# A binary 3x3 convolution on eight cores: top sums finished in PSUM, one TensorE hop for the group statistics

## The chip, the cores and the metric

The kernel runs on the 8 cores of one Trainium2 chip. Each core takes 4 of the 32 images and all the weights; the cores don't talk to each other. The metric is the device time in microseconds of the slowest core; lower is better.

## The reference

```python
N, C, H, W = (32, 128, 56, 56); O, KH, KW = (128, 3, 3)

def _gn(v, G=32, eps=1e-05):                 # group norm, 4 channels to a group
    g = v.reshape(B_, G, C_ // G, H_, W_)
    m = jnp.mean(g, axis=(2, 3, 4), keepdims=True)
    s = jnp.var(g, axis=(2, 3, 4), keepdims=True)
    return ((g - m) / jnp.sqrt(s + eps)).reshape(v.shape)

def _L0_conv_ref(x, weight, bias0):
    ma = x + bias0
    ba = jnp.sign(ma)
    scaling = jnp.mean(jnp.abs(weight), axis=(1, 2, 3), keepdims=True)
    bw = jnp.sign(weight) * scaling
    return conv(ba, bw, stride 1, padding 1)

x = x + _L0_conv_ref(_gn(x), L0_conv_weight, L0_conv_bias0)
```

Only the sign of the normalised input goes into the convolution. So sign(x + offset) is enough, with offset = bias x std - mean of the group, where std is the root of the group's variance plus eps. The convolution sums +1 and -1, all integers of at most 1152, and each output channel is multiplied with one scale.

## The kernel before

An image has 128 channels, one per partition, and 56 x 56 pixels. Its top half (28 rows) and its bottom half are convolved at once. VectorE packs them into one number, packed = RADIX x bottom sign + top sign (`pack`, L433 to 439), and TensorE sums the packed numbers over 9 taps into PSUM (`conv`, L534 to 550). A bank holds one chunk, 7 rows x 56 = 392 columns, so an image has 4 chunks and 36 matmuls. The chunks of an image are grouped into pieces (`PIECES`, L47) of one or two chunks: two- and one-chunk pieces are worked on separately, and "(1, 2)" below means piece 2 of image 1. Seven banks hold sums in turn (`BANKS`), the eighth the small sums.

After a piece's sums, ScalarE divides by RADIX and adds a large number so that the low 16 bits of the result are the bottom sum (`round_sums`, L341). VectorE takes RADIX times the bottom from the sums and has the top sum (`take_top`, L441, which frees the bank). Both halves are then multiplied by the scale and added to the image, which stands in SBUF and is stored from there. This is divided by hand among three engines: VectorE does both in one instruction (`finish`, L449); or ScalarE multiplies (`scale_conv`, L348, the list `SCALED`) and GpSimd adds (`add_scaled`, L260); or GpSimd does both (`scale_and_add_top`, L265).

The statistics of a group take a longer way. VectorE reads an image with bn_stats as its four or five loads land (`stats`, L415) and joins them per channel (`aggregate`, L423). TensorE averages the means over the four channels of each group (`avg_mean`, L514), ScalarE squares each channel's distance from it (`square_dev`, L308), TensorE averages variances and squares (`avg_var`, L522), ScalarE copies the sum and adds eps (`copy_var`, L314), GpSimd takes the root with a power (`make_std`, L238), and ScalarE makes the offset (`make_offset`, L318). Then ScalarE makes signs, piece by piece (`make_signs`, L325).

The weights' signs are made by ScalarE (`sign_weights`, L301). The sums of the weights' magnitudes are made by GpSimd, a product and four adds (`sum_weights`, L242), then summed over partitions by a matmul.

There is no planner. Every engine has its instructions in an order written out by hand at the end of its block, and waits on semaphores in that order: SP stores at L204, GpSimd from L275, ScalarE from L356, VectorE from L458, TensorE from L552. An instruction that waits holds all that stand behind it on its engine. `warm_up` (L529) are matmuls with no use, ahead of the first convolution and on both sides of the first statistics.

## Time and profile before

| | us |
|---|---|
| time, median of 3 runs (lowest to highest) | 63.21 (63.06 to 63.26) |
| profiled execution: span of the slowest core, core 1 | 61.7 |
| spans of all cores | 58.5 to 61.7 |
| busy: VectorE / TensorE / GpSimd / ScalarE | 46.8 / 42.3 / 39.8 / 32.4 |
| idle TensorE that waited for a pack of VectorE, in the convolutions | 3.2 |

A span runs from a core's first instruction to its last. The profiled execution's time outside the span isn't in its page; against the median of the runs it is 1.5 us. In the traces PE is TensorE, DVE is VectorE, ACT is ScalarE, POOL is GpSimd and SP is SyncE, which issues the loads and stores. PEclk is the share of TensorE's full clock (2.4 GHz) that was granted.

### The profile page before, as it was taken

How to read it: one execution, taken by the hardware profiler on the slowest of the kernel's cores; microseconds unless marked ns; L12 is line 12 of the kernel's file. 1: busy time of each engine (PE TensorE's matmuls, PEld its weight loads, DVE VectorE, ACT ScalarE, POOL GpSimd, SP SyncE). 2: the span in 40 equal slices, each digit the busy share in tenths (PEclk: the TensorE clock that was granted, in tenths of full speed). 3: DMA queues.
4: the chain of work that ended last, by engine and by line, in shares of the span. 5: the costliest groups of instructions: out<-in, count | busy, mean ns of one | idle time of the engine just before them, and what ended most of it. 6: DMA issues, size and time to landing. Idle time of an engine off the chain costs nothing.

```text
span 61.7 us, 698 instructions; the slowest of 8 cores (58.5 to 61.7 us)
## 1 busy us (share of the span) xinstructions
PE 42.3 (68%) x218; PEld 39.6 (64%) x218; DVE 46.8 (76%) x63; ACT 32.4 (52%) x57; POOL 39.8 (64%) x55
## 2 busy tenths in 40 slices
PE   0069940016999999899989799999959929290000
PEld 0069920016999999899989598989939728270000
DVE  0000062980869999999999999988999999999940
ACT  2700000004799321889999997649999650707000
POOL 5890000000399994299999999999999998191400
PEclk9999999555555699999999999999999999999955
DMA  0675799999999999743123075054482556099883
GB/s 0 77 232 66 218 256 327 315 318 318 319 354 332 315 304 325 310 163 136 51 84 130 2 302 216 5 197 193 194 331 100 197 226 269 22 398 360 338 306 136
DMA packets 5909, 13.50 MB, mean 219 GB/s; under 512 B 784, under 2 KB 3088, under 8 KB 5904
## 3 DMA queue, kind: packets, MB, share of 16 engines
q1 hardware_dynamic: 5760, 13.44, 64.4%
q14 instruction: 3, 0.02, 0.2%
q8 instruction: 2, 0.03, 0.2%
q10 hardware_dynamic: 144, 0.00, 0.1%
HBM read 7.01 MB, written 6.42 MB: 218 GB/s over the span
## 4 chain that ended last, share of the span: by engine, by line
DVE 33%; POOL 24%; PE 18%; DMA 15%; ACT 3%; issue 2%; SPq 1%; ACTq 0%
DVE image L455 16%; DMA image<-x 15%; POOL image L257 14%; PE conv_ps L532 9%; DVE conv_top L445 7%; DVE packed L437 5%; PE conv_ps L546 5%; POOL conv_top L270 5%; DVE chunk_stats L419 4%; POOL std L240 4%; PE small_ps L525 2%; PE small_ps L519 1%; PE small_ps L526 1%; ACT dev_sq L311 1%; ACT rounded L345 1%
## 5 line engine op out<-in xcount | busy, mean ns | idle before, releaser
L546 PE MATMUL conv_ps<-packed,taps 128*128 128x392 f32 x144 | 29.2, 354 | 3.3 <-DVE packed L437 3.2
L546 PEld LDWEIGHTS conv_ps<-packed,taps 128*128 128x128 f32 x144 | 26.0, 190 | 4.8 <-DVE packed L437 4.8
L419 DVE BATCH_NORM_STATS2 chunk_stats<-image 128x6 f32<-128x448 f32 x28 | 15.6, 609 | 11.5 <-DMA image<-x 11.5
L257 POOL TENSOR_TENSOR image<-image,scaled 128x392 f32<-128x392 f32 (+1 forms) x9 | 13.6, 1529 | 2.9 <-ACT scaled L353 2.9
L437 DVE SCALAR_TENSOR_TENSOR packed<-sign 128x392 fp32r<-128x392 f16 (+3 forms) x11 | 12.5, 1132 | 0.5 <-ACT sign L332 0.5
L532 PE MATMUL conv_ps<-group_avg 128*128 128x128 f32 x48 | 10.2, 406 | 3.6 <-POOL minus_avg L228 3.6
L532 PEld LDWEIGHTS conv_ps<-group_avg 128*128 128x128 f32 x48 | 9.8, 314 | 3.6 <-POOL minus_avg L228 3.6
L240 POOL TENSOR_TENSOR std<-g_var,half 128x1 f32<-128x1 f32 x4 | 2.9, 736 | 13.3 <-ACT g_var L316 13.3
L345 ACT ACTIVATE rounded<-conv_ps 128x392 f32<-128x392 f32 (+1 forms) x11 | 7.1, 641 | 7.0 <-PE conv_ps L546 7.0
L455 DVE SCALAR_TENSOR_TENSOR image<-conv_top,scale,image 128x784 f32<-128x784 f32 (+1 forms) x6 | 9.2, 1536 | 0.1
L257 POOL TENSOR_TENSOR image<-image,conv_top 128x392 f32<-128x392 f32 (+1 forms) x5 | 8.2, 1636 | 0.3
L445 DVE SCALAR_TENSOR_TENSOR conv_top<-rounded,conv_ps 128x392 f32<-128x392 int16 (+1 forms) x11 | 7.9, 729 | 0.5 <-ACT rounded L345 0.5
L311 ACT ACTIVATE dev_sq<-small_ps,mean_var 128x1 f32<-128x1 f32 x4 | 1.0, 253 | 12.9 <-PE small_ps L519 12.9
L338 ACT ACTIVATE sign<-image,offset 128x784 f16<-128x784 f32 (+3 forms) x7 | 7.7, 1117 | 0.0
L332 ACT ACTIVATE sign<-image,offset 128x560 f16<-128x560 f32 (+3 forms) x8 | 6.6, 868 | 0.1
L353 ACT ACTIVATE scaled<-rounded,scale 128x392 f32<-128x392 int16 (+1 forms) x9 | 6.5, 731 | 0.1
L519 PEld LDWEIGHTS small_ps<-mean_var,minus_avg 128*128 128x128 f32 x8 | 1.5, 218 | 6.2 <-DVE mean_var L425 6.2
L519 PE MATMUL small_ps<-mean_var,minus_avg 128*128 128x1 f32 x8 | 1.5, 260 | 5.7 <-DVE mean_var L425 5.7
L270 POOL TENSOR_TENSOR conv_top<-conv_top,scale 128x392 f32<-128x392 f32 x4 | 4.9, 1237 | 0.0
L251 POOL TENSOR_TENSOR w_abs<-w_abs 128x128 f32<-128x128 f32 (+2 forms) x4 | 4.1, 1021 | 0.3
L244 POOL TENSOR_TENSOR w_abs<-w_raw,taps 128x1152 f32<-128x1152 f32 x1 | 2.6, 2633 | 0.3 <-ACT taps L305 0.3
L455 DVE SCALAR_TENSOR_TENSOR image<-rounded,scale,image 128x784 f32<-128x784 int16 x2 | 2.6, 1308 | 0.0
(31 smaller groups left out, 20.5 us busy)
## 6 DMA issues: line engine op xcount, KB each, us to landing
image<-x SPq DMA_DIRECT2D x11, 448.0 KB, 11.3
out<-image SPq DMA_DIRECT2D x10, 392.0 KB, 2.5
out<-image SPq DMA_DIRECT2D x12, 196.0 KB, 2.0
image<-x SPq DMA_DIRECT2D x6, 224.0 KB, 10.1
w_raw<-weight SPq DMA_DIRECT2D x1, 576.0 KB, 10.1
bias<-bias ACTq DMA_DIRECT2D x1, 0.5 KB, 7.6
```

The source lines that it names most:

```text
L257: nc.gpsimd.tensor_tensor(x_i, x_i, scaled_half(i, bottom, chunks), ALU.add).then_inc(out_ready[i, p, bottom], 1)
L270: nc.gpsimd.tensor_tensor(whole, whole, scale[:, :].unsqueeze(1).broadcast_to([O, end - first, CHUNK]), ALU.mult).then_inc(pool_scaled, 1)
L332: ins = nc.scalar.activation(sign[i][:, at:to, :], image_rows[i][:, at:to, :], ACT.Sign, bias=offset[i][:, :])
L338: ins = nc.scalar.activation(signs, pixels, ACT.Sign, bias=offset[i][:, :])
L345: nc.scalar.activation(rounded[i][:, first:end, :], conv_ps[:, banks(i, (first, end)), 0:CHUNK], ACT.Copy, scale=1.0 / RADIX, bias=ROUND). ...
L353: nc.scalar.activation(scaled_half(i, bottom, chunks), whole, ACT.Copy, scale=scale[:, :]).then_inc(scaled_ready, 1)
L419: ins = nc.vector.bn_stats(chunk_stats[i][:, c, :], image[i][:, stats_pixels(i, (c, c + 1))])
L437: nc.vector.scalar_tensor_tensor(packed[i][:, first:end, 1:PW - 1], sign[i][:, first + HALF:end + HALF, :], float(RADIX), sign[i][:, first ...
L445: nc.vector.scalar_tensor_tensor(conv_top[i][:, first:end, :], conv_bottom(i, (first, end)), -float(RADIX), conv_ps[:, banks(i, (first, en ...
L455: nc.vector.scalar_tensor_tensor(x_i, whole, scale[:, :], x_i, ALU.mult, ALU.add).then_inc(out_ready[i, p, bottom], 1)
L532: nc.tensor.matmul(conv_ps[:, BANKS - 1, 0:C], group_avg[:, :], group_avg[:, :], start=True, stop=True)
L546: ins = nc.tensor.matmul(conv_ps[:, banks(i, (c, c + 1)).start, 0:CHUNK], taps[:, t, :], window, start=t == 0, stop=t == TAPS - 1, skip_gr ...
```

## The change

Each item is followed in the diff below.

- **Top sums.** After the rounding ScalarE makes a fp16 copy of the bottom sums (`bottom_to_fp16`). TensorE multiplies it with a diagonal matrix of -RADIX and adds that to the same bank (`take_bottom_off`), so that the bank holds the top sums; VectorE finishes the top half from PSUM in one instruction (`finish_top`), which frees the bank. `take_top`, `scale_conv` and the top parts of GpSimd are gone; the last piece keeps the old way (`finish_last`). RADIX is 4094, a number that fp16 holds.
- **Statistics.** VectorE spreads each channel's count, mean and variance over a row of four places (`spread_channels`), one TensorE hop collects them for a group (`gather`, a first matmul that adds eps and a second with the data), and VectorE joins them with bn_aggr (`group_stats`) and makes the offset (`make_offset`), after the power that stays on GpSimd.
- **Weights.** VectorE sums the magnitudes in one reduction.
- **Bottom halves.** GpSimd multiplies and adds (`finish_bottom`) for nine pieces, VectorE for the last two.
- **Orders.** All five are written anew, with six banks of sums in place of seven, other pieces for image 1, and fewer warm-up matmuls, which now wait for the third load of image 0.

```diff
-RADIX = 4095
+RADIX = 4094
-BANKS = 7
+BANKS = 6
+SMALL, WARM = 6, 7
-PIECES = [[(0, 1), (1, 2), (2, 4)], [(0, 1), (1, 3), (3, 4)], [(0, 2), (2, 4)], [(0, 2), (2, 3), (3, 4)]]
+PIECES = [[(0, 1), (1, 2), (2, 4)], [(0, 1), (1, 2), (2, 4)], [(0, 2), (2, 4)], [(0, 2), (2, 3), (3, 4)]]
-WARM_UP = 12
+WARM_UP = (6, 6)
+STORES = [(0, 0, 1), (0, 0, 0), (0, 1, 1), (0, 1, 0), (0, 2, 0), (0, 2, 1), (1, 0, 1), (1, 0, 0), (1, 1, 1), (1, 1, 0),
+          (1, 2, 0), (1, 2, 1), (2, 0, 0), (2, 0, 1), (2, 1, 0), (2, 1, 1), (3, 0, 0), (3, 0, 1), (3, 1, 1), (3, 1, 0),
+          (3, 2, 1), (3, 2, 0)]
...
 GpSimd
+            def finish_bottom(i, p):
+                nonlocal done
+                done += 1
+                pool.wait_ge(rounded_ready, NUMBER[i, p] + 1)
+                part = scaled[i][:, slice(*PIECES[i][p]), :]
+                nc.gpsimd.tensor_scalar(part, conv_bottom(i, p), scale[:, :], None, ALU.mult).then_inc(scaled_ready, 1)
+                pool.wait_ge(scaled_ready, done)
+                nc.gpsimd.tensor_tensor(pixels(i, p, 1), pixels(i, p, 1), part, ALU.add).then_inc(out_ready[i, p, 1], 1)
             make_std(0)
             make_std(1)
             pool.wait_ge(scale_ready, 1)
+            finish_bottom(0, 0)
+            finish_bottom(0, 1)
+            finish_bottom(0, 2)
             make_std(2)
+            finish_bottom(1, 0)
+            finish_bottom(1, 1)
             make_std(3)
+            finish_bottom(1, 2)
+            finish_bottom(2, 0)
+            finish_bottom(2, 1)
+            finish_bottom(3, 0)
...
 ScalarE
+            def bottom_to_fp16(i, p):
+                chunks = slice(*PIECES[i][p])
+                act.wait_ge(rounded_ready, NUMBER[i, p] + 1)
+                nc.scalar.activation(bottom16[i][:, chunks, :], rounded[i][:, chunks, :], ACT.Copy,
+                                     bias=-ROUND).then_inc(bottom16_ready, 1)
             sign_weights(0)
             sign_weights(1)
+            make_signs(0, 0)
             sign_weights(2)
             make_signs(0, 1)
             make_signs(0, 2)
             round_sums(0, 0)
+            bottom_to_fp16(0, 0)
             round_sums(0, 1)
+            bottom_to_fp16(0, 1)
             make_signs(1, 0)
             make_signs(1, 1)
             round_sums(0, 2)
+            bottom_to_fp16(0, 2)
+            make_signs(1, 2)
             round_sums(1, 0)
+            bottom_to_fp16(1, 0)
+            round_sums(1, 1)
+            bottom_to_fp16(1, 1)
             make_signs(2, 0)
+            round_sums(1, 2)
+            bottom_to_fp16(1, 2)
             make_signs(2, 1)
             make_signs(3, 0)
             round_sums(2, 0)
+            bottom_to_fp16(2, 0)
+            make_signs(3, 1)
+            make_signs(3, 2)
             round_sums(2, 1)
+            bottom_to_fp16(2, 1)
             round_sums(3, 0)
+            bottom_to_fp16(3, 0)
             round_sums(3, 1)
+            bottom_to_fp16(3, 1)
             round_sums(3, 2)
...
 VectorE
+            def spread_channels(i):
+                dve.wait_ge(chunk_stats_ready, i + 1)
+                nc.vector.bn_aggr(channel[i][:, 1:3], chunk_stats[i][:, :, :].rearrange("c n s -> c (n s)"))\
+                    .then_inc(channel_ready, 1)
+                dve.wait_ge(channel_ready, i + 1)
+                nc.vector.tensor_tensor(spread[i][:, :, :], place[:, :].unsqueeze(2).broadcast_to([C, GROUP_CH, 3]),
+                                        channel[i][:, :].unsqueeze(1).broadcast_to([C, GROUP_CH, 3]),
+                                        ALU.mult).then_inc(spread_ready, 1)
+            def group_stats(i):
+                dve.wait_ge(gathered_ready, i + 1)
+                nc.vector.bn_aggr(group[i][:, :], gathered[i]).then_inc(group_ready, 1)
+            def finish_top(i, p):
+                dve.wait_ge(tops_in_psum, NUMBER[i, p] + 1)
+                nc.vector.scalar_tensor_tensor(pixels(i, p, 0), sums(i, p), scale[:, :], pixels(i, p, 0),
+                                               ALU.mult, ALU.add).then_inc(out_ready[i, p, 0], 1)
 (the order, from image 1 on)
             stats(1, 0)
             pack(0, 0)
+            pack(0, 1)
             stats(1, 1)
+            pack(0, 2)
             stats(1, 2)
             stats(1, 3)
+            spread_channels(1)
+            group_stats(1)
+            sum_weights()
+            make_offset(1)
             stats(2, 0)
+            make_scale()
+            pack(1, 0)
+            pack(1, 1)
+            finish_top(0, 0)
+            finish_top(0, 1)
+            pack(1, 2)
             stats(2, 1)
             stats(2, 2)
             stats(2, 3)
+            spread_channels(2)
+            finish_top(0, 2)
+            group_stats(2)
             stats(3, 0)
+            make_offset(2)
             stats(3, 1)
+            finish_top(1, 0)
+            pack(2, 0)
+            finish_top(1, 1)
+            pack(2, 1)
             stats(3, 2)
             stats(3, 3)
+            spread_channels(3)
+            group_stats(3)
+            finish_top(1, 2)
+            make_offset(3)
+            finish_top(2, 0)
             pack(3, 0)
             pack(3, 1)
             pack(3, 2)
+            finish_top(2, 1)
+            finish_top(3, 0)
+            finish_bottom(3, 1)
+            finish_top(3, 1)
+            finish_last()
...
 TensorE
+            def take_bottom_off(i, p):
+                pe.wait_ge(bottom16_ready, NUMBER[i, p] + 1)
+                for c in range(*PIECES[i][p]):
+                    ins = nc.tensor.matmul(psum[:, banks(i, (c, c + 1)).start, 0:CHUNK], minus_radix[:, :],
+                                           bottom16[i][:, c, :], start=False, stop=True, skip_group_check=True)
+                ins.then_inc(tops_in_psum, 1)
+            warm_up(WARM_UP[0])
+            gather(0)
+            warm_up(WARM_UP[1])
             conv(0, 0)
             conv(0, 1)
+            take_bottom_off(0, 0)
+            conv(0, 2, {2: lambda: gather(1), 5: lambda: take_bottom_off(0, 1)})
+            sum_scale()
             conv(1, 0)
+            conv(1, 1, {8: lambda: take_bottom_off(0, 2)})
+            conv(1, 2, {2: lambda: take_bottom_off(1, 0), 6: lambda: take_bottom_off(1, 1)})
+            gather(2)
+            conv(2, 0, {5: lambda: take_bottom_off(1, 2)})
+            conv(2, 1, {1: lambda: gather(3), 6: lambda: take_bottom_off(2, 0)})
+            conv(3, 0, {6: lambda: take_bottom_off(2, 1)})
             conv(3, 1)
+            take_bottom_off(3, 0)
+            conv(3, 2, {6: lambda: take_bottom_off(3, 1)})
```

In `conv(i, p, after)` the number in `after` is the tap behind which the named step stands. In the orders a line with + is new at its place; calls that were there before are shown without a sign, and removed ones are left out.

## Rows read from the trace of the kernel before

**Rows 1.** The page: its first lines, the chain by line, one instruction group.
```profile
span 61.7 us, 698 instructions; the slowest of 8 cores (58.5 to 61.7 us)
...
PE 42.3 (68%) x218; PEld 39.6 (64%) x218; DVE 46.8 (76%) x63; ACT 32.4 (52%) x57; POOL 39.8 (64%) x55
...
DVE image L455 16%; DMA image<-x 15%; POOL image L257 14%; PE conv_ps L532 9%; DVE conv_top L445 7%; DVE packed L437 5%; PE conv_ps L546 5%; POOL conv_top L270 5%; DVE chunk_stats L419 4%; POOL std L240 4%; PE small_ps L525 2%; PE small_ps L519 1%; PE small_ps L526 1%; ACT dev_sq L311 1%; ACT rounded L345 1%
...
L419 DVE BATCH_NORM_STATS2 chunk_stats<-image 128x6 f32<-128x448 f32 x28 | 15.6, 609 | 11.5 <-DMA image<-x 11.5
```

**Rows 2.** Instructions in order of time: start, duration (us), engine, line, [idle before].
```profile
13.29 0.34 DVE L425 BATCH_NORM_AGGREGATE mean_var<-chunk_stats 128x2 f32<-128x42 f32 x1
...
13.69 0.59 PE L519 MATMUL small_ps<-mean_var,minus_avg 128*128 128x1 f32 x2 [5.33 <-DVE mean_var L425]
...
16.05 0.56 POOL L240 TENSOR_TENSOR std<-g_var,half 128x1 f32<-128x1 f32 x1 [11.35 <-ACT g_var L316]
...
17.12 1.32 ACT L332 ACTIVATE sign<-image,offset 128x560 f16<-128x560 f32 x2
...
18.48 1.64 DVE L437 SCALAR_TENSOR_TENSOR packed<-sign 128x504 fp32r<-128x504 f16 x1 [0.49 <-ACT sign L332]
...
20.75 3.71 PE L546 MATMUL conv_ps<-packed,taps 128*128 128x392 f32 x18
```

**Rows 3.** The same view, GpSimd's sum of the weights.
```profile
16.94 2.63 POOL L244 TENSOR_TENSOR w_abs<-w_raw,taps 128x1152 f32<-128x1152 f32 x1 [0.33 <-ACT taps L305]
...
19.65 4.32 POOL L251 TENSOR_TENSOR w_abs<-w_abs 128x512 f32<-128x512 f32 x4
```

**Rows 4.** The same view, VectorE from image 2's statistics to the end.
```profile
27.92 0.33 DVE L425 BATCH_NORM_AGGREGATE mean_var<-chunk_stats 128x2 f32<-128x42 f32 x1
...
28.23 0.69 DVE L437 SCALAR_TENSOR_TENSOR packed<-sign 128x504 fp32r<-128x504 f16 x1
...
43.95 1.72 DVE L437 SCALAR_TENSOR_TENSOR packed<-sign 128x896 fp32r<-128x896 f16 x1
...
45.60 0.96 DVE L445 SCALAR_TENSOR_TENSOR conv_top<-rounded,conv_ps 128x784 f32<-128x784 int16 x1
...
58.76 0.63 DVE L455 SCALAR_TENSOR_TENSOR image<-conv_top,scale,image 128x392 f32<-128x392 f32 x1
```

**Rows 5.** The same view, GpSimd in the middle of the run.
```profile
27.38 0.84 POOL L270 TENSOR_TENSOR conv_top<-conv_top,scale 128x392 f32<-128x392 f32 x1
...
36.93 1.69 POOL L270 TENSOR_TENSOR conv_top<-conv_top,scale 128x392 f32<-128x392 f32 x1
...
40.95 2.25 POOL L257 TENSOR_TENSOR image<-image,conv_top 128x784 f32<-128x784 f32 x1
```

**Rows 6.** The same view, ScalarE in the middle and at the end.
```profile
33.89 1.96 ACT L332 ACTIVATE sign<-image,offset 128x952 f16<-128x952 f32 x2
...
38.84 0.95 ACT L353 ACTIVATE conv_top<-conv_top,scale 128x784 f32<-128x784 f32 x1 [0.70 <-DVE conv_top L445]
...
45.74 0.81 ACT L345 ACTIVATE rounded<-conv_ps 128x784 f32<-128x784 f32 x1
...
55.59 0.50 ACT L345 ACTIVATE rounded<-conv_ps 128x392 f32<-128x392 f32 x1 [1.88 <-PE conv_ps L546]
```

**Rows 7.** The same view, TensorE's convolutions of images 1 to 3.
```profile
35.66 1.88 PE L546 MATMUL conv_ps<-packed,taps 128*128 128x392 f32 x9
...
37.98 7.11 PE L546 MATMUL conv_ps<-packed,taps 128*128 128x392 f32 x36
...
53.63 1.93 PE L546 MATMUL conv_ps<-packed,taps 128*128 128x392 f32 x9 [1.11 <-DVE packed L437]
```

**Rows 8.** Stretches of core 1: busy time (count) per engine, granted clock, DMA share, GB/s.
```profile
8.00:11.00 3.00, 0.36 (x4) 0.16 (x2) 1.63 (x3) 0.00 (x0) 0.00 (x0) 0.97 0.98 291
...
11.00:13.70 2.70, 0.01 (x1) 0.01 (x1) 2.60 (x6) 0.00 (x0) 0.00 (x0) 0.50 1.04 320
...
21.00:22.00 1.00, 1.00 (x7) 1.00 (x7) 1.00 (x3) 0.00 (x0) 0.92 (x2) 0.97 0.97 265
```

345 lines of the change are left out of this document (115 added, 230 removed).

## The prediction

> **What bounds the kernel now.** I read the page first: VectorE is the busiest engine, 46.8 of 61.7 us, TensorE has 42.3, and the chain that ended last spends most on VectorE and GpSimd, with L455, L257 and L445 ahead [rows 1]. Then the slowest core's instructions in order of time, engine by engine. The reader is to see there that the image-3 matmuls stand apart (the last piece starts at 53.63 after an idle TensorE, and ScalarE rounds it at 55.59) because their packs come late, and that VectorE adds the last sum at 58.76 + 0.63 = 59.4 [rows 4, 6, 7]. From there to the end of the span are 2.3 us, the last store. All sums are made on core 1, the slowest of eight (58.5 to 61.7 us) [rows 1]. Its span is 61.7 us, the median of the timed runs 63.2, so 1.5 us lie outside the span; I add them at the end.
>
> **Start of image 0.** Before: aggregate done at 13.63, then PE, ACT, PE, ACT, POOL, ACT, and the first signs at 17.12: 3.5 us [rows 2]. After: spread 0.13, a PE pair 0.59, a bn_aggr of 12 values (that of 42 took 0.34; I take 0.20, bounds 0.1 and 0.34), POOL's power 0.56, the offset on VectorE 0.13, and five hops of about 0.07, as between 13.63 and 13.69: 1.96 us, so signs at 15.6. No row has spread or offset; they are the smallest elementwise operations, bounds 0.06 and 0.34. Signs 1.32, then pack(0,0): it took 1.64 us while GpSimd worked on w_abs and 0.69 later [rows 2 to 4]; now GpSimd is idle. conv(0,0) starts at 17.7, not 20.75. The second warm-up, half as long, ends before that. VectorE waits in this chain, but most of its 11.5 us of waiting for loads lies there anyway [rows 1]. Lead: 3.0 us. If the first warm-up, which now waits for the third load, ends late, up to 1 us of it goes.
>
> **Weights.** GpSimd loses 6.9 us (a product and four adds) [rows 3]. VectorE gains a reduction of 1152 values: from 0.61 us for bn_stats of 448 [rows 1] I take 1.3 (bounds 0.6 and 2.6; strided reading is in no row). It stands between group_stats(1) and make_offset(1), so ScalarE, idle by then, waits for it.
>
> **Images 0 and 1.** By durations of rows in the queues' order (signs about 1.1 ns a value, rounds 0.5 or 0.8, a pack 0.69 for 504 values, so 0.6 for one chunk and 1.0 to 1.2 for two, stats 0.55 to 0.61, 18 matmuls 3.58 [rows 1, 4, 6, 7]): stats(1) done 22.4, spread 22.95, gather(1) waits 0.1 in conv(0,2), group_stats 23.5, reduction 24.85, offset(1) 25.0, conv(1,0) at 27.1. The signs of (1,2) are queued on ScalarE behind round and fp16 of (0,2) (0.8 + 0.95): done 30.3; pack(1,2) 31.3. conv(1,2) is 3.58 plus two taken-off bottoms. A fp16 matmul of 392 columns is in no trace; the f32r one has 0.20 and I take that, bounds 0.1 and 0.35. conv(1,2) ends at 35.4; before at 37.5 [rows 7]. The seventh bank is gone, but each conv's bank is free long before it starts (finish_top(0,1) at 29.4 for (1,2), finish_top(0,2) at 35.4 for (2,0)). Lead: 2 us.
>
> **The first new wait.** This step decides. Before, aggregate(2) stood at 27.92 [rows 4], the statistics were an image ahead, and the signs of (2,0) were made at 33.89 [rows 6], long before conv(1,2) ended. After, stats(2,1) to (2,3) are queued behind pack(1,2), which waits for ScalarE until 30.3; five of 0.55 are done at 34.0, spread at 34.5, and gather(2) stands on TensorE behind all of conv(1,2). So after 35.4: gather 0.35, group_stats 0.25, GpSimd's power 0.6, stats(3,0) ahead of the offset on VectorE (0.5 more), offset 0.15, signs 1.96, pack(2,0) 1.0 alone and up to 1.7 beside GpSimd [rows 4]: conv(2,0) at 40.6, before at 37.98 [rows 7]. TensorE stands 4.9 us; the lead of 2 is now a lag of 2.6. On ScalarE round(1,2) is queued behind signs(2,0) too.
>
> **The clock.** The warm-up of before left TensorE 0.36 us of work after 8 us; the granted clock was 0.97 on average in 8 to 11 us and 0.50 in 11 to 13.7, so it fell about 2.5 us after the work. Work began again at 13.69, and the full 2.4 GHz were back at 21 [rows 2, 8]. A stand of 4.9 us is longer than those 2.5, so conv(2,0) should run at 1.2 GHz. 20 matmuls of 392 columns: 0.20 each at the full clock; at the lower no row has one, bounds 0.20 and 0.40; 392 columns at 1.2 GHz are 0.33. If all run so, 20 x 0.13 = 2.6 are lost, 1.5 if the clock comes back on the way. I take 2.2. The Trainium skill ("TensorE: Matmul & The Clock Gate", section "HAM oscillation — how this bites in real kernels") says that a long pause between bursts puts the clock back to half and the next burst starts cold: with it the sum is 70.0, without it 67.8. The trace's first pause agrees (0.97, then 0.50).
>
> **The second new wait.** conv(2,0) ends at 40.6 + 4.0 + 2.2 = 46.8. Four matmuls 0.8, gather(3) 0.3: 47.9. Between gather(3) (after tap 1 of conv(2,1)) and take_bottom_off(2,0) (after tap 6) TensorE has 2.0 us of matmuls. On the other side stand group_stats 0.25, finish_top(1,2) 0.95 ahead of make_offset(3) (it covers the power), offset 0.15, signs(3,0) 1.96, and only behind them on ScalarE round(2,0) 0.81 and bottom_to_fp16(2,0). The last is in no row; the round's 0.81 and the scaled copy's 0.95 bound it [rows 6], I take 0.95. Sum 5.1: 53.0, so TensorE stands 3 us more. Take off 0.4: 53.4. On VectorE finish_top(2,0) is queued ahead of pack(3,0); it reads PSUM like L445, 0.96 [rows 4], then the pack, 1.0 to 1.7: 55.7, while TensorE has 0.8 us of work left. conv(3,0) 4.0: 59.7. conv(3,1) with two taken-off matmuls 2.2, conv(3,2) 2.0: 63.9. Their rounds and copies come in time.
>
> **The tail.** Round 0.50 and a hop [rows 6], conv_top 0.55 (between half of L445's 0.96 and L455's 0.63), bottom 0.6, top 0.63 [rows 4]: 66.2. With 2.3 for the store: span 68.5. With 1.5 outside: **70.0 us**, 11% above 63.2.
>
> **What is saved off the path.** VectorE: L445's work goes on as finish_top at the same price, eight L455 become three (0.63 for a single chunk); the new small ones cost 2.3 and the reduction 1.3. I put it at 6 us less, but they become idle time, spent waiting for ScalarE and TensorE. ScalarE swaps ten scaled copies for ten fp16 copies, even. GpSimd swaps 14 adds, 4 products and the weights for 9 product-and-add pairs (14 chunks). Loads don't move; SP's stores wait for their halves in the new order, each with room behind the one before.
>
> **Rivals.**
> (a) The clock stays up: all terms the same less 2.2: 67.8.
> (b) It falls again in the second stand (3 us, 1.2 of work, 1.3 idle), and conv(3,0) and part of (3,1) run at 1.2 GHz: 20 x 0.13 = 2.6, 72.6. For it: the time is that of the slowest of eight cores. Against it: a wait of 1.1 us did nothing [rows 7], and a pause this broken is not in the trace.
> (c) GpSimd decides. make_std(3) at 48.8 holds four two-chunk bottoms, which then run back to back: product 1.7 (0.84 a chunk) + add 2.25 [rows 5] = 3.95 each, done at 64.6, hidden before 66.2. From 4.3 each on it decides; at 4.7 (a single chunk's product took 1.69 where VectorE disturbed it) done at 67.6, then four more stores at 0.35 each on SP's queue: 69.0 + 2.3 + 1.5 = 72.8. The Trainium skill ("GPSIMD Engine Reference", section "4.1 Engine selection") has GpSimd's one-input operations at about line rate and two-input ones twice as slow; by it a product would take half of that and (c) falls away. No row has a one-input product.
> (d) The other side, faster: VectorE's relief decides. If the signs of (2,0) and (3,0) came early, VectorE would end at 59.4 - 6 = 53.4, TensorE at 17.7 + 159 matmuls at 0.2 + gathers 1.5 = 51, + 2.3 for the rounds of the end; with some stalls the span is 58 and the time 59.5. It decides only if offset(3) is ready 3 us before conv(2,0) ends; the place of gather(3), after tap 1 of conv(2,1), excludes that, and even with group_stats, offsets and hops at nothing the two stands shrink by only 1.5 of 8 us.
>
> **Chances.** My forecast 0.42, (a) 0.22, (b) 0.22, (c) 0.08, (d) 0.06. The low end is (a) less 1.5 for cheaper small steps, 66.3; the high end (b) or (c) plus 0.5 for dearer reduction and packs, 73.2; (d) is left out. A measurement tells about 0.3% from no change. Faster 0.05, same 0.02, slower 0.93.
>
> **What would show it.** Signs of image 0 at 15.6 and conv(0,0) at 17.7; conv(1,2) ending at 35.4; TensorE idle near 5 us before conv(2,0) and 3 us inside conv(2,1); granted clock 0.5 in conv(2,0); VectorE near 41 us busy, idle behind ScalarE. The prediction is wrong if the signs of image 2 begin before conv(1,2) ends, or if take_bottom_off(2,0) doesn't wait.

## The result, and the profile after

The changed kernel took 75.85 us (median of 4 runs, 75.43 to 76.96) against 63.14 (63.04 to 63.26): a ratio of 1.2013, 95% interval 1.1947 to 1.2079. It is slower, as forecast, but by 12.7 us and not 6.9: 75.85 lies above the range of 66.3 to 73.2. The profiled execution took 75.59, its span is 73.9, so 1.7 us lie outside it; the span was forecast as 68.5, and the question is where 5.4 us come from. Some executions of any kernel here fall into a second, slower state, so medians below are of all runs while ratios and their intervals, by which runs are compared, are of the undisturbed ones alone, and where no ratio is given only one run was undisturbed and its time stands in brackets.

The page, as far as it answers to [rows 1]:

```profile
span 73.9 us, 657 instructions; the slowest of 8 cores (69.5 to 73.9 us)
...
PE 44.2 (60%) x201; PEld 40.0 (54%) x201; DVE 44.8 (61%) x72; ACT 30.2 (41%) x41; POOL 37.7 (51%) x58
...
PEclk9999999999999996599999855589995556999996
...
DVE 32%; PE 25%; ACT 20%; DMA 12%; issue 4%; SPq 1%; DVEq 1%; POOL 1%
...
L506 PE MATMUL psum<-packed,taps 128*128 128x392 f32 x144 | 37.1, 417 | 9.6 <-DVE packed L384 9.6
```

No engine is busier than 61% of the span. The row PEclk has three dips while TensorE works (the 6 at its end lies behind the last matmul); the forecast had one. The matmuls took 417 ns each on average, and TensorE waited 9.6 us for packs, against 3.2 before.

TensorE of core 1 in order of time (start, duration, line, [idle before]), answering to [rows 7]:

```profile
17.64 3.58 PE L506 MATMUL psum<-packed,taps 128*128 128x392 f32 x18 [1.78 <-DVE packed L384]
...
28.18 5.07 PE L506 MATMUL psum<-packed,taps 128*128 128x392 f32 x18 [2.14 <-DVE packed L384]
...
37.25 0.37 PE L481 MATMUL psum<-spread,same_group 128*128 128x12 f32 x2
42.44 4.29 PE L506 MATMUL psum<-packed,taps 128*128 128x392 f32 x12 [4.82 <-DVE packed L384]
...
49.81 0.37 PE L481 MATMUL psum<-spread,same_group 128*128 128x12 f32 x2
...
55.18 0.57 PE L492 MATMUL psum<-bottom,minus_radix 128*128 128x392 f16 x2 [3.06 <-ACT bottom L296]
...
57.88 4.78 PE L506 MATMUL psum<-packed,taps 128*128 128x392 f32 x14 [0.82 <-DVE packed L384]
...
67.22 0.68 PE L506 MATMUL psum<-packed,taps 128*128 128x392 f32 x2
```

The two waits of the forecast stand there at about their forecast lengths, 4.82 us before conv(2,0) (4.9) and 3.06 before take_bottom_off(2,0) (3). But the same 18 matmuls took 3.58 us in conv(0,0) and 5.07 in conv(1,0), and conv(3,0) was slow as well. The stretches of core 1 (PE busy and count, PEld, DVE, ACT, POOL, granted clock, DMA share, GB/s) show why:

```profile
28.00:30.00 2.00, 1.82 (x6) 1.82 (x7) 1.67 (x4) 1.97 (x3) 1.92 (x3) 0.55 0.05 12
...
44.00:46.00 2.00, 2.00 (x8) 2.00 (x7) 1.99 (x4) 0.00 (x0) 0.00 (x0) 0.50 0.55 201
...
58.00:60.00 2.00, 2.00 (x6) 2.00 (x7) 2.00 (x2) 0.81 (x1) 2.00 (x2) 0.50 0.35 135
...
62.00:64.00 2.00, 2.00 (x12) 1.74 (x11) 0.96 (x1) 0.23 (x1) 1.92 (x2) 0.92 0.00 0
```

At 0.50 TensorE has 1.2 GHz of 2.4: three convolutions began there. VectorE, in what the forecast priced ([rows 4] of before):

```profile
23.44 2.17 DVE L374 TENSOR_REDUCE w_sum<-w_raw 128x128 f32<-128x1152 f32 x1
25.52 0.27 DVE L369 TENSOR_SCALAR offset<-std,bias,group 128x1 f32<-128x1 f32 x1
...
30.92 1.75 DVE L384 SCALAR_TENSOR_TENSOR packed<-sign 128x784 fp32r<-128x784 f16 x1 [1.25 <-ACT sign L285]
...
35.72 1.04 DVE L357 TENSOR_TENSOR spread<-place,channel 128x12 f32<-128x12 f32 x1
...
67.04 2.25 DVE L395 SCALAR_TENSOR_TENSOR image<-rounded,scale,image 128x392 f32<-128x392 int16 x1
...
70.77 0.61 DVE L405 SCALAR_TENSOR_TENSOR image<-conv_top,scale,image 128x392 f32<-128x392 f32 x1
```

And GpSimd, whose adds answer to those of [rows 5]:

```profile
27.00 1.27 POOL L242 TENSOR_SCALAR scaled<-rounded,scale 128x392 f32<-128x392 int16 x1 [2.85 <-DVE scale L379]
...
30.82 1.02 POOL L244 TENSOR_TENSOR image<-image,scaled 128x392 f32<-128x392 f32 x1
...
34.86 1.87 POOL L244 TENSOR_TENSOR image<-image,scaled 128x784 f32<-128x784 f32 x1
...
50.52 0.57 POOL L248 TENSOR_TENSOR std<-group,half 128x1 f32<-128x1 f32 x1 [7.26 <-DVE group L363]
51.07 2.25 POOL L242 TENSOR_SCALAR scaled<-rounded,scale 128x784 f32<-128x784 int16 x1
...
64.70 2.25 POOL L242 TENSOR_SCALAR scaled<-rounded,scale 128x784 f32<-128x784 int16 x1 [0.28 <-ACT rounded L290]
67.03 1.84 POOL L244 TENSOR_TENSOR image<-image,scaled 128x784 f32<-128x784 f32 x1
```

Read the last two views together. A spread takes 0.17 us elsewhere; the one at 35.72 took 1.04, until 36.76, and the GpSimd add beside it ended at 36.73. The pack of (1,2) at 30.92 took 1.75 where the pack of the same size of image 2 took 0.98; the add beside it ended at 31.84. A bottom of one chunk takes 0.61; the one at 67.04 ended at 69.29, and the add beside it at 68.87. The instruction of VectorE waited for the end of the add.

What ended the span? Core 5, whose span is 73.3, has the last instructions of VectorE and of GpSimd further apart:

```profile
66.02 0.62 DVE L395 SCALAR_TENSOR_TENSOR image<-rounded,scale,image 128x392 f32<-128x392 int16 x1
...
68.69 0.62 DVE L405 SCALAR_TENSOR_TENSOR image<-conv_top,scale,image 128x392 f32<-128x392 f32 x1
```
```profile
66.22 2.12 POOL L244 TENSOR_TENSOR image<-image,scaled 128x784 f32<-128x784 f32 x1
```

There the bottom wasn't held, VectorE ended at 69.3, and the span still ended 5.0 us after GpSimd's last add (68.34). On all eight cores the span ends 4.9 to 5.2 us after that add, but anything from 2.4 to 4.2 after VectorE's last instruction. The add makes the bottom of (3,0), and four halves stand behind it in SP's list of stores. On core 1 both ways lead to about the same end: 68.87 + 5.0, and 71.38 + 2.5. From make_std(3) to this add GpSimd works without a pause on six of the eight cores; on core 1 it waits 0.28 us for the sums of conv(3,0), on core 4 1.05.

How the 5.4 us come together on core 1 by GpSimd's way, measured less forecast:

| | forecast | measured | adds |
|---|---|---|---|
| conv(0,0) starts | 17.7 | 17.64 | -0.1 |
| conv(1,0) starts | 27.1 | 28.18 | 1.1 (reduction 2.17 for 1.3) |
| conv(2,0) starts | 40.6 | 42.44 | 0.8 (pack(1,2) and the spread held by GpSimd's adds, 0.8 and 0.9, partly covered) |
| make_std(3) ends | 48.8 | 51.09 | 0.5 (the forecast fall of the clock took 2.6 and not 2.2) |
| GpSimd's last add ends | 64.6 | 68.87 | 2.0 (four pairs at 4.45 each for 3.95, with the wait of 0.28) |
| span ends | 68.5 | 73.9 | 1.1 (5.0 of stores behind that add for 3.9) |

TensorE's way was late as well: conv(3,0) started at 57.88 for 55.7, with a fall of the clock that was not forecast, and TensorE ended at 67.9 for 63.9. But by GpSimd's way this fall reaches the end of core 1 only as that wait of 0.28 us.

The fall in conv(1,0) cost nothing. On cores 1, 4 and 6, where the 18 matmuls took 5.07 us, conv(2,0) starts 14.26 us after conv(1,0), on the other five, at 3.57 or 3.58, 14.23 or 14.24. The statistics of image 2 wait for VectorE: on core 1 finish_top(0,2), behind the held spread, ended at 37.7 and gather(2) on TensorE at 37.6.

### The profile page after: what moved, and what is told of

It is laid out like the page before. It is cut to its first block, busy times and chain, and to the rows that moved or that the text cites. A ratio compares the mean times of both kernels' runs of the same rounds, so it can differ in the third digit from the quotient of the medians.

```text
span 73.9 us, 657 instructions; the slowest of 8 cores (69.5 to 73.9 us)
## 1 busy us (share of the span) xinstructions
PE 44.2 (60%) x201; PEld 40.0 (54%) x201; DVE 44.8 (61%) x72; ACT 30.2 (41%) x41; POOL 37.7 (51%) x58
## 4 chain that ended last, share of the span: by engine, by line
DVE 32%; PE 25%; ACT 20%; DMA 12%; issue 4%; SPq 1%; DVEq 1%; POOL 1%
PE psum L506 17%; DMA image<-x 12%; ACT sign L279 9%; DVE chunk_stats L346 8%; DVE packed L384 7%; DVE image L390 6%; ACT sign L285 4%; PE psum L474 4%; DVE image L395 4%; ACT bottom L296 4%; ACT rounded L290 3%; PE psum L492 3%; DVE spread L357 2%; DVE offset L369 1%; PE psum L481 1%
## 5 line engine op out<-in xcount | busy, mean ns | idle before, releaser
L506 PE MATMUL psum<-packed,taps 128*128 128x392 f32 x144 | 37.1, 417 | 9.6 <-DVE packed L384 9.6
L506 PEld LDWEIGHTS psum<-packed,taps 128*128 128x128 f32 x144 | 32.3, 234 | 10.9 <-DVE packed L384 10.4
L242 POOL TENSOR_SCALAR scaled<-rounded,scale 128x784 f32<-128x784 int16 (+1 forms) x9 | 17.7, 1971 | 3.1 <-DVE scale L379 2.8
L244 POOL TENSOR_TENSOR image<-image,scaled 128x784 f32<-128x784 f32 (+1 forms) x9 | 13.6, 1516 | 0.7
L390 DVE SCALAR_TENSOR_TENSOR image<-psum,scale,image 128x392 f32<-128x392 f32 (+1 forms) x10 | 8.1, 817 | 8.9 <-PE psum L492 8.9
L474 PE MATMUL psum<-same_group 128*128 128x128 f32 x24 | 4.7, 368 | 10.6 <-DMA image<-x 10.6
L290 ACT ACTIVATE rounded<-psum 128x392 f32<-128x392 f32 (+1 forms) x11 | 7.0, 641 | 9.0 <-PE psum L506 9.0
L285 ACT ACTIVATE sign<-image,offset 128x784 f16<-128x784 f32 (+2 forms) x7 | 7.6, 1106 | 0.0
L296 ACT ACTIVATE bottom<-rounded 128x392 f16<-128x392 f32 (+1 forms) x10 | 6.9, 694 | 0.3
L492 PE MATMUL psum<-bottom,minus_radix 128*128 128x392 f16 x15 | 4.7, 368 | 3.2 <-ACT bottom L296 3.2
## 6 DMA issues: line engine op xcount, KB each, us to landing
image<-x SPq DMA_DIRECT2D x11, 448.0 KB, 12.7
```

Source lines behind the costliest of these rows:

```text
L242: nc.gpsimd.tensor_scalar(part, conv_bottom(i, p), scale[:, :], None, ALU.mult).then_inc(scaled_ready, 1)
L244: nc.gpsimd.tensor_tensor(pixels(i, p, 1), pixels(i, p, 1), part, ALU.add).then_inc(out_ready[i, p, 1], 1)
L285: ins = nc.scalar.activation(signs, values, ACT.Sign, bias=offset[i][:, :])
L290: nc.scalar.activation(rounded[i][:, slice(*PIECES[i][p]), :], sums(i, p), ACT.Copy, scale=1.0 / RADIX, bias=ROUND).then_inc(rounded_ready, 1)
L296: nc.scalar.activation(bottom16[i][:, chunks, :], rounded[i][:, chunks, :], ACT.Copy, bias=-ROUND).then_inc(bottom16_ready, 1)
L390: nc.vector.scalar_tensor_tensor(pixels(i, p, 0), sums(i, p), scale[:, :], pixels(i, p, 0), ALU.mult, ALU.add).then_inc(out_ready[i, p, 0], 1)
```

## The experiments

Each run was compared with the kernel before on the same chip (63.16 to 63.35 us). Parts 1 to 4 take one suspect each, part 5 has the new statistics alone, part 6 all orders anew. Diffs are against the changed kernel unless the text says otherwise.

**1. The clock.** Useless matmuls go into TensorE's stands, so that it does not rest before conv(1,0), conv(2,0), take_bottom_off(2,0) and conv(3,0).

```diff
+            warm_up(8)
             conv(1, 0)
...
             gather(2)
+            warm_up(21)
             conv(2, 0, {5: lambda: take_bottom_off(1, 2)})
-            conv(2, 1, {1: lambda: gather(3), 6: lambda: take_bottom_off(2, 0)})
+            conv(2, 1, {1: lambda: gather(3), 6: lambda: (warm_up(12), take_bottom_off(2, 0))})
+            warm_up(4)
             conv(3, 0, {6: lambda: take_bottom_off(2, 1)})
```

A first version had 6, 15, 9 and 2.

> The changed kernel with useless matmuls in TensorE's four stands (6 before conv(1,0), 15 before conv(2,0), 9 ahead of take_bottom_off(2,0), 2 before conv(3,0)). Theory 1 (the two new waits make the chain, and the clock that falls in the stands adds to it): granted clock at 1.0 through, conv(2,0) and its two taken-off matmuls take 4.0 instead of 6.5 us and conv(3,0) 4.0 instead of 5.9; the stand before conv(1,0) gives nothing back, because VectorE sets the next offset. Time 75.6 - 4.4 = 71.2. The waits themselves stay (4.8 and 3.1 us, now filled). Theory 2 (the sums in PSUM cost by themselves: ScalarE's extra copy, fp16 matmuls, GpSimd's bottoms): no gain beyond 1 us, 75.

Measured 74.14 (73.07). The fillers were shorter than reckoned and left 1.74 us of rest before conv(2,0) on the slowest core, where 12 matmuls took 3.09 us. Hence the longer ones:

> The changed kernel with TensorE's four stands filled to their ends. In fill_stands one useless matmul took 0.24 us, not 0.30, so the stand before conv(1,0) was filled to two thirds, that before conv(2,0) for 3.6 of 5.3 us, that before take_bottom_off(2,0) for 2.2 of 3.2, and the clock fell once more. Here 8, 21, 12 and 4. If the clock is the missing part: granted clock 1.0 from conv(0,0) to the last conv, no convolution matmul above 0.21 us, conv(2,0) to gather(3) in 5.0 us instead of 7.3, time 71 to 71.5 (75.85 - 2.4 - 1.9), so the clock costs 4.5 us of the 12.7 and the waits the rest. If it is not: above 73.5.

Measured 73.90 (ratio 1.1575, 1.1487 to 1.1663). TensorE and VectorE of the slowest core, core 1:

```profile
42.57 2.47 PE L506 MATMUL psum<-packed,taps 128*128 128x392 f32 x12 [0.40 <-DVE packed L384]
...
55.36 2.85 PE L506 MATMUL psum<-packed,taps 128*128 128x392 f32 x14 [0.51 <-DVE packed L384]
...
62.78 0.68 PE L506 MATMUL psum<-packed,taps 128*128 128x392 f32 x2
```
```profile
64.50 1.99 DVE L395 SCALAR_TENSOR_TENSOR image<-rounded,scale,image 128x392 f32<-128x392 int16 x1
66.42 0.61 DVE L405 SCALAR_TENSOR_TENSOR image<-conv_top,scale,image 128x392 f32<-128x392 f32 x1
```

No fall is left: 4.29 us became 2.47, 4.78 became 2.85, and TensorE ended at 63.46 (62.78 + 0.68), 4.4 us earlier, from a start of conv(0,0) 0.1 later. Of that, conv(2,0) to gather(3) gives 2.6 and conv(3,0) 1.9; the stand before conv(1,0) gives nothing, conv(2,0) starts 14.24 us after conv(1,0) as before. But the span ends at 71.1, only 2.8 earlier, and the ratios (1.2013 and 1.1575) say 2.8 too. GpSimd, which worked without a pause from 48.6, ended its last add at 66.07, 2.8 earlier, and the span ends 5.0 after it; after 68 us nothing but stores moves, at 374 GB/s. make_std(3), which waits for the gather behind conv(2,0), ended 2.4 us earlier (48.64), and the wait of 0.28 is gone: these two are the gain. The clock is worth 4.4 us to TensorE and 2.8 to the time, nearly all of it the fall that the forecast had; no run filled one stand alone.

**2. GpSimd's products.** ScalarE scales the bottoms (`ACT.Copy` with the scale, behind the fp16 copies), GpSimd only adds.

```diff
-                nc.gpsimd.tensor_scalar(part, conv_bottom(i, p), scale[:, :], None, ALU.mult).then_inc(scaled_ready, 1)
+                nc.scalar.activation(scaled[i][:, slice(*PIECES[i][p]), :], conv_bottom(i, p), ACT.Copy,
+                                     scale=scale[:, :]).then_inc(scaled_ready, 1)
```

> The changed kernel with the bottom halves scaled by ScalarE (0.53 to 0.95 us each) and only added by GpSimd, whose product took 1.27 us a chunk. All other orders stay. Theory 1 (order of statistics makes the chain): GpSimd's product is not on the chain, but VectorE's two-input instructions beside it took longer (pack(1,2) 1.75, spread 1.04, the bottom of (3,1) 2.25); these come down to 1.0, 0.2 and about 1, so 2 us less, 73.5; the two stands stay. Rival (GpSimd's slow bottoms are the main cost of the change): 69 or less.

Measured 76.32 (1.1938, 1.1890 to 1.1986): no gain clear of the noise, the interval overlaps that of the changed kernel. conv(2,0) stood at 42.39 and take_bottom_off(2,0) waited 3.06 us as before; the products were not ahead of either wait. The adds only moved: pack(1,2) came down to 0.97 us, but the spread, expected at 0.2, took 1.66, and the packs of image 3 had adds beside them:

```profile
35.29 1.66 DVE L369 TENSOR_TENSOR spread<-place,channel 128x12 f32<-128x12 f32 x1
...
56.76 5.36 DVE L396 SCALAR_TENSOR_TENSOR packed<-sign 128x896 fp32r<-128x896 f16 x3
```

3.69 us for the three packs in the changed kernel, 5.36 here. The bottom of (3,1) wasn't held (0.62), and VectorE ended at 70.16, 1.2 earlier; the span, 74.2, still ended 5.0 after GpSimd's last add (69.21). Is the product dear because it reads every second 16-bit number? The next run lets it read the dense fp16 copy.

```diff
-                nc.gpsimd.tensor_scalar(part, conv_bottom(i, p), scale[:, :], None, ALU.mult).then_inc(scaled_ready, 1)
+                nc.gpsimd.tensor_scalar(part, bottom16[i][:, slice(*PIECES[i][p]), :], scale[:, :], None, ALU.mult)\
+                    .then_inc(scaled_ready, 1)
```

> The changed kernel with GpSimd's product reading the contiguous fp16 bottom instead of every second int16 word. It took 1.27 us for one chunk and 2.25 to 2.97 for two. If the strided int16 reading is what costs, one chunk takes about 0.5 and two 0.9 us; if it is the per-partition scale or the conversion, it stays at 1.27 and 2.25. By theory 1 GpSimd is not on the chain except through VectorE's last bottom (2.25 us beside a GpSimd add): the time stays within 1 us, 75.

Measured 76.41 (1.2066, 1.1986 to 1.2145), and the product is the same:

```profile
27.12 1.27 POOL L242 TENSOR_SCALAR scaled<-bottom,scale 128x392 f32<-128x392 f16 x1 [2.84 <-DVE scale L379]
```

Then both, the longer fillers and the scaling by ScalarE:

> The kernel after with the longer useless matmuls in TensorE's stands (8, 21, 12 and 4 of them, as in the run fill_more) and, on top of that, the bottoms scaled by ScalarE, so that GpSimd only adds. Theory one: the clock costs 4.4 us of TensorE's end, and GpSimd's late products and the bunched stores took 2 of them back; then the granted clock is 1.0, TensorE ends at about 63.5, GpSimd's last add is over by 66, VectorE ends near 66.5 and the time is 70 to 71. Theory two: GpSimd was not what held the tail of fill_more (a queue on ScalarE or VectorE was); then the time stays at 73 to 74 although TensorE ends at 63.5.

Measured 73.02 (1.1523, 1.1450 to 1.1595): by the ratios 0.3 us under the fillers alone, which is inside the intervals, and not 3. On core 6, with conv(0,0) at 18.00 and TensorE's end at 63.5, GpSimd ended at 64.94 and VectorE at 65.90, the span at 70.2. Its stretches after that (PE, PEld, DVE, ACT, POOL, granted clock, DMA share, GB/s):

```profile
66.00:68.00 2.00, 0.00 (x0) 0.00 (x0) 0.00 (x0) 0.00 (x0) 0.00 (x0) 0.96 1.02 377
68.00:70.00 2.00, 0.00 (x0) 0.00 (x0) 0.00 (x0) 0.00 (x0) 0.00 (x0) 0.50 0.49 184
```

No engine works, all 16 DMA engines do. In SP's list of stores bottom (3,0) stands ahead of four halves of 196 KB; it came at 64.94, and 392 + 4 x 196 KB at 377 GB/s are 3.2 us, with the landing some 5 by my estimate, 5.3 measured. So GpSimd's late bottom holds the end through the queue of stores, with or without its products. In all ten versions with this list of stores, the changed kernel among them, the span ends 4.9 to 5.6 us after GpSimd's last add on every core; in the two of part 6 in which VectorE makes this bottom and the list is reordered, it ends 2.3 to 2.8 us after VectorE. The order of the stores alone was not tried. The slowest core, 71.8, also had a cold conv(0,0) (18 matmuls in 5.52 us).

**3. The weights' sum.** First it goes back to GpSimd, behind the first pack:

> The changed kernel with the sum of the weights given back to GpSimd (product and four adds, after the first pack), where GpSimd is idle. It took 2.17 us on VectorE, between group_stats(1) and make_offset(1), where 1.3 was forecast. Theory 1: the offset of image 1 comes about 1.3 us earlier (the power is then what it waits for), conv(1,0) starts at 26.7 instead of 28.2, TensorE stands under 1 us there and the clock stays up in conv(1,0); everything behind moves by 1.3 to 1.6: 74.2. If VectorE's queue and not the chain sets the pace there, nothing is gained: 75.6.

Measured 75.24 (1.1904, 1.1818 to 1.1991): 0.7 us better by the ratios, but the intervals overlap. GpSimd's product of the weights, 18.28 to 20.94, held a pack of VectorE that takes 0.57 us elsewhere:

```profile
18.71 2.65 DVE L394 SCALAR_TENSOR_TENSOR packed<-sign 128x392 fp32r<-128x392 f16 x1 [0.57 <-ACT sign L300]
```

Then it goes to idle engines: ScalarE writes the magnitudes in fp16, nine small matmuls sum the taps.

```diff
+                nc.scalar.activation(w_abs[:, :], w_raw[:, :], ACT.Abs).then_inc(w_sum_ready, 1)
...
-            sum_weights()
...
-                nc.tensor.matmul(scale_ps, w_sum[:, :], ones[:, :], start=True, stop=True).then_inc(scale_in_psum, 1)
+                for t in range(TAPS):
+                    ins = nc.tensor.matmul(scale_ps, w_abs[:, t * O:(t + 1) * O], ones16[:, :], start=t == 0,
+                                           stop=t == TAPS - 1)
+                ins.then_inc(scale_in_psum, 1)
```

> The kernel after with the weights' magnitudes taken by ScalarE in fp16 and summed over the taps by nine small matmuls; VectorE has no reduction. Theory one: the reduction of 2.17 us stands on the chain between the group statistics and the offset of image 1; then that offset is ready at about 24.2 in place of 25.5, conv(1,0) starts at about 26.8 in place of 28.2, TensorE stands less than 1 us there and the clock does not fall, and the time is about 74.0 to 74.5. Theory two: VectorE's packs of image 1 come no earlier, since ScalarE's signs set them, and the clock falls all the same: the time stays at 75.8.

Measured 73.78 (1.1671, 1.1621 to 1.1720): 2.1 us less. Core 0 in order of time, VectorE's offset of image 1, then TensorE:

```profile
24.84 0.27 DVE L373 TENSOR_SCALAR offset<-std,bias,group 128x1 f32<-128x1 f32 x1 [0.74 <-POOL std L248]
```
```profile
26.20 0.38 PE L486 MATMUL psum<-ones,w_abs 128*128 128x1 f16 x9
27.42 3.58 PE L508 MATMUL psum<-packed,taps 128*128 128x392 f32 x18 [0.84 <-DVE packed L383]
```

The offset comes 0.95 us after the statistics (23.89), in the changed kernel 2.21 (23.31 to 25.52). The stand before conv(1,0) shrinks from 2.14 to 0.84, and the clock does not fall there on any core; in the changed kernel it fell there on 3 of 8 (cores 1, 4 and 6: 5.07, 5.08, 5.07 us for 18 matmuls, the others 3.57 or 3.58). The two later falls stay, on all cores. The gain isn't the clock, as that fall cost nothing. About 1.3 us lie ahead of conv(1,0), where the offset comes earlier; another 1.0 lie between conv(1,0) and conv(2,0) (13.29 us for 14.26), where the edit moved GpSimd's adds off two instructions of VectorE:

```profile
30.25 0.98 DVE L383 SCALAR_TENSOR_TENSOR packed<-sign 128x784 fp32r<-128x784 f16 x1 [0.95 <-ACT sign L285]
...
34.28 0.17 DVE L361 TENSOR_TENSOR spread<-place,channel 128x12 f32<-128x12 f32 x1
```

So the reduction cost by its length, and by where it put GpSimd's adds.

**4. The order of the statistics.** spread and gather of images 2 and 3 go an image ahead, as in the kernel before: the bn_stats of image 2 ahead of pack(1,2), gather(2) ahead of conv(1,2), gather(3) into conv(2,0), and GpSimd's powers ahead with them. TensorE's part of the diff:

```diff
-            conv(1, 2, {2: lambda: take_bottom_off(1, 0), 6: lambda: take_bottom_off(1, 1)})
             gather(2)
-            conv(2, 0, {5: lambda: take_bottom_off(1, 2)})
-            conv(2, 1, {1: lambda: gather(3), 6: lambda: take_bottom_off(2, 0)})
+            conv(1, 2, {2: lambda: take_bottom_off(1, 0), 6: lambda: take_bottom_off(1, 1)})
+            conv(2, 0, {4: lambda: gather(3), 5: lambda: take_bottom_off(1, 2)})
+            conv(2, 1, {6: lambda: take_bottom_off(2, 0)})
```

> The changed kernel with the statistics of images 2 and 3 an image ahead again on VectorE, gather(2) before conv(1,2), gather(3) inside conv(2,0), and the powers moved ahead on GpSimd; nothing else. Theory 1: conv(2,0) starts at about 38.5 instead of 42.4, TensorE no longer stands 4.8 and 3.1 us, the clock stays up from there, TensorE ends near 57; then GpSimd's bottoms, at 4.1 to 4.8 us for two chunks, end last at about 61.5 and the time is about 66. Theory 2: the time stays above 73.

Measured 72.51 (71.19): at 71.19 half of the gain that I expected. The wait before conv(2,0) fell from 4.82 to 1.90 us (its first 10 matmuls still took 3.04 us, for 2.1 at the full clock), TensorE ended at 60.5 and VectorE at 63.56. Then GpSimd was last, at 65.49, and the stores behind it ended at 70.8. One of its adds (37.46 to 39.31) held a pack that takes 1.1 alone, and its last add ended after VectorE; VectorE and GpSimd in order of time:

```profile
37.72 2.55 DVE L384 SCALAR_TENSOR_TENSOR packed<-sign 128x896 fp32r<-128x896 f16 x1
...
62.94 0.62 DVE L405 SCALAR_TENSOR_TENSOR image<-conv_top,scale,image 128x392 f32<-128x392 f32 x1
```
```profile
63.66 1.83 POOL L244 TENSOR_TENSOR image<-image,scaled 128x784 f32<-128x784 f32 x1
```

With this order the products are on the path, so ScalarE's scaling was added to it:

> stats_ahead with the bottom halves scaled by ScalarE. In stats_ahead GpSimd ended last (65.5 us) and pack(2,0) took 2.55 us beside its products. If order and GpSimd's product are the two causes: GpSimd ends before VectorE, pack(2,0) takes 1 to 1.3 us, TensorE ends near 58, the time is about 65 and still above before by 2 us, because offset(1) comes as late as in the changed kernel. If the sums in PSUM cost by themselves, it stays above 69.

Measured 67.00 (1.0463, 1.0420 to 1.0506). The edit that gave nothing in part 2 is worth about 5 us here (the ratio is 66.3 us against this chip's 63.35, for 71.19), though ScalarE does some of its scalings at other places in its queue. In part 4's first run GpSimd worked without a pause from 44.9 us to its end; here it waits twice for ScalarE, 2.8 and 3.8 us.

**5. The statistics' hop alone**, in the kernel before: spread, gather, group_stats and the offset on VectorE, each gather at avg_var's place.

> The kernel before with the new group statistics alone (spread on VectorE, one TensorE hop, group_stats and offset on VectorE), nothing else changed; the order of statistics stays an image ahead. The hop brings the first signs from 17.1 to 15.6 us. VectorE, which ends the kernel before, gets about 0.8 us per image more. Theory 1 (VectorE bound in before, chain short enough there): within 1 us of before, 62.5 to 64. If the hop itself is what costs in the changed kernel: 66 or more.

Measured 72.67 (71.28), a miss by 7 us and more. VectorE waited 9.4 us in all for gathers, which TensorE had queued behind convolutions; what stands behind a late gather in VectorE's queue, the next packs too, waits with it. On the slowest core conv(0,0) was cold after 4.10 us of rest (5.74 for 18 matmuls). With the gathers where avg_mean stood and the first warm-up behind the third load:

> The kernel before with the new group statistics alone, the hops now on TensorE where avg_mean stood (gather(1) behind conv(0,1), gather(2) behind conv(0,2), gather(3) behind conv(1,1)) and the first warm-up behind the third load. before_hop took 72.7: group_stats waited 9.4 us on VectorE for hops queued behind convolutions that waited for VectorE's own packs. If the place of the hop is what costs, VectorE waits under 2 us for it and the time is 63 to 65. If the hop costs wherever it stands: above 68.

Measured 72.35 (1.1434, 1.1368 to 1.1501), no better. group_stats(0) now waited 2.60 us behind 12 warm-up matmuls (two passes each), and pack(0,0) took 3.05 beside GpSimd's product of the weights, so that conv(0,0) began at 23.01 (20.75 before, [rows 2]), cold again, 6.12. By the expectation's own words this is the side on which the hop costs wherever it stands. I did not separate these causes further; that the hop is bad in itself isn't shown, only that in the old orders it costs 9 us. Part 6 has the hop in new orders and is faster than the kernel before, with everything else changed as well.

**6. All orders anew.** Statistics ahead, the weights on ScalarE and TensorE, bottoms scaled by ScalarE:

> ahead_and_act with all orders written anew: the weights' magnitudes made by ScalarE in fp16 and summed by nine small matmuls (nothing on VectorE), offset(1) covered by stats(2,0), pack(3,0) ahead of finish_top(2,0), take_bottom_off one piece later, the bottom of (3,1) ahead of the last tops. From the durations seen: conv(1,0) at 26.9, conv(2,0) at 36.4, conv(3,0) at 44.5, TensorE ends at 53, VectorE at 55.5, span 58, time 59.5, under the kernel before. If another resource binds (stores, VectorE), 62 to 64.

Measured 64.07 (1.0131, 1.0077 to 1.0186). TensorE ended at 55.5 and VectorE at 58.1, but ScalarE was some 90% busy from 30 to 56 us and the stores bunched (span 62.5). So the bottoms of (2,0), (2,1) and (3,0) went to VectorE, in one instruction each, some calls moved, and the stores went into the order in which their halves come. The diff is against the version before, and shows VectorE's end:

```diff
             pack(3, 0)
+            finish_bottom(2, 0)
             pack(3, 1)
+            finish_top(2, 0)
+            finish_bottom(2, 1)
             pack(3, 2)
             finish_top(2, 1)
-            finish_bottom(3, 1)
+            finish_bottom(3, 0)
             finish_top(3, 0)
+            finish_bottom(3, 1)
```

> best1 (64.1) with VectorE making the bottoms of (2,0), (2,1), (3,0) in one instruction each (no GpSimd work late), the tops of (0,0), (0,1) before the statistics of image 2, the rounding of (2,1) ahead of the signs of (3,2), and stores in the order in which halves come ready. In best1 VectorE ended at 58.1 and the stores at 62.5, since 2.4 MB came ready after 54 us, and ScalarE was 90% busy. If the late stores were the bound: (2,1) and (3,0) leave 2 to 3 us earlier, VectorE ends at 57, span 60, time 61.5, under before. If VectorE's sum of work binds instead: 63.5 to 64.

Measured 62.20 (0.9699, 0.9623 to 0.9776). These steps were not tried one by one. Last, `WARM_UP = (6, 9)` in place of (6, 6):

> The kernel best2 with nine in place of six warm-up matmuls behind the first gather. If conv(0,0) is cold on most cores after the 2.3 us in which TensorE has nothing (18 matmuls took 5.09 us in place of 3.58), it runs at the full clock now, 1.5 us are saved there, of which 0.3 to 0.8 us reach the end: 61.5 to 61.9, against 62.2. If the start of image 1 hides them, 62.2 stays.

Measured 61.54 (0.9661, 0.9601 to 0.9721), faster than both kernels; whether the three matmuls themselves gave anything isn't settled, the intervals of the two overlap. It and the version before it have the sums in PSUM and the fp16 copies too, so these don't cost by themselves. The busy times on its page, GpSimd's 14.2 us above all, answer to [rows 1]:

```profile
PE 40.4 (67%) x214; PEld 36.3 (61%) x214; DVE 40.4 (67%) x74; ACT 34.7 (58%) x48; POOL 14.2 (24%) x46
```

## Why the prediction was wrong, and where it was right

The path to the two new waits was right. The 5.4 us of span that were missing are GpSimd's last pairs (2.0), the stores behind them (1.1), the reduction (1.1), waits of VectorE for GpSimd (0.8) and a forecast fall of the clock that was larger (0.5), as the table above has them.

**Start of image 0: right.** Signs at 15.54 (15.6), conv(0,0) at 17.64 (17.7).

**Weights: the first term that was mis-sized.** "I take 1.3 (bounds 0.6 and 2.6)" was 2.17. The row that it started from gives more than it took: 0.61 us for 448 values are 1.57 for 1152, and this reduction strides by 128 values on top. It was rightly put on the path and moved conv(1,0) by most of its 1.1 us.

**Images 1 and 2: waits of VectorE for GpSimd, put at nothing.** The forecast had "a pack 0.69 for 504 values, so 0.6 for one chunk and 1.0 to 1.2 for two" and 0.13 for a spread. pack(1,2) took 1.75 and the spread of image 2 1.04, both held by adds of GpSimd. The sum allowed for this ("up to 1.7 beside GpSimd") only at pack(2,0), and took 1.0 there.

**The first and the second new wait: right, the first partly by luck.** 4.82 for 4.9, 3.06 for 3, each behind the instructions that I named. But the 4.82 has TensorE's late end of conv(1,2) in it, from a fall that the forecast did not have; on the five cores without that fall the wait was 5.18. With the statistics ahead, which shortens both, 75.85 became 72.51 (71.19), and with GpSimd's products off the path as well 67.0.

**GpSimd: the step that failed.** The forecast took 3.95 us for a pair of product and add, had GpSimd "done at 64.6, hidden before 66.2", and let the span end with VectorE's last instruction: "With 2.3 for the store: span 68.5." It also said "From 4.3 each on it decides." The pairs took 4.45 on average, GpSimd was done at 68.87, and it decided: its last bottom and the 5.0 us of stores from there on ended the span. That was the mechanism of rival (c), at 0.08. A product of two chunks was 2.25 us, and 2.95 beside packs, not 1.7: the 0.84 of [rows 5] that I read it from is a tensor_tensor with the scale spread out, the new kernel has a tensor_scalar. (c) put 3.7 us of stores behind GpSimd's end, also too little.

**The clock: a second step that failed, at little cost.** "So it fell about 2.5 us after the work" gave me one fall, in the stand of 4.9 us, at 2.2 us; that one measured 2.6. But the clock fell again in the second stand, on all eight cores, and conv(3,0) took 1.9 us more; that was rival (b), at 0.22. "A pause this broken is not in the trace" was an absence of rows, and I used it as evidence. On three cores, the slowest among them, it also fell after 2.14 us of rest before conv(1,0). The first pause of before was one observation, of one core; in the changed kernel 2.13 or 2.14 us of rest meant a fall on some cores and none on others. I took that one pause as the measure of all, with no bounds; with them (b) is no rival but likely. The fillers show what all falls cost: 4.4 us of TensorE's end, against 2.2, but 2.8 of the time.

**The tail of VectorE: another mis-sized term.** The bottom of 0.6 took 2.25, since it waited for GpSimd's add. The rows were there: the pack of 1.72 beside GpSimd [rows 4], which was in my working for packs, and in the trace of before even the same instruction, 1.27 us beside an add:

```profile
56.98 1.27 DVE L455 SCALAR_TENSOR_TENSOR image<-conv_top,scale,image 128x392 f32<-128x392 f32 x1
```
```profile
56.82 1.01 POOL L257 TENSOR_TENSOR image<-image,scaled 128x392 f32<-128x392 f32 x1 [1.40 <-ACT scaled L353]
```

The Trainium skill ("GPSIMD Engine Reference", section "4.1 Engine selection") puts GpSimd's one-input operations at about line rate and two-input ones at half. The traces disagree: 2.25 us for the product of 784 values, 1.84 for the add, so the measurement decides and (c) stood better than that rule made it.

**Range.** Its high end added 0.5 us to (b) or (c) "for dearer reduction and packs", though the reduction's own upper bound alone lay 1.3 above the sum. The misses were of one sign and added up.

**Off the path.** VectorE's 6 us less came out as 2.0 (46.8 to 44.8), in part as waits for GpSimd count as busy (pack(1,2), spread and bottom alone are 3.3 us of it), and none of it reached the end.

## What to carry to other kernels

List every rest of TensorE that an edit creates or lengthens, and put the clock's price on each with bounds, not on the longest alone. Then ask who waits for the slow stretch: the fall in conv(1,0) was free, that in conv(3,0) nearly so, and that in conv(2,0) cost its whole length, as the last statistics were gathered behind it. A gain freed on one engine goes to whoever is next: nearly the same edit was worth nothing with one wait ahead of it and about 5 us with that wait gone, so judge an edit with the current bound removed. Queue statistics an image ahead. For the end, follow every engine that makes a stored half, not the one that computes last: a late half holds all that stand behind it in the list of stores, so let it stand late there.
